# One program per engine instead of four blocks, and the neighbour sum moved to VectorE: a graph layer kernel on one core

**Profiler page.** How to read it: one execution, slowest core, us unless ns; L and a number is a source line. 1 busy time by engine, 2 the same in 40 slices (tenths; PEclk the granted TensorE clock), 3 DMA queues, 4 the chain that set the end, 5 groups by cost and what they waited for, 6 DMA issues and landing times. The chain is left out here.

```text
span 1024.5 us, 13553 instructions
## 1 busy us (share of the span) xinstructions
PE 701.5 (68%) x3025; PEld 464.3 (45%) x3026; DVE 709.2 (69%) x2868; ACT 337.7 (33%) x1481; POOL 397.3 (39%) x458
## 2 busy tenths in 40 slices
PE   1267866878677786768767787776527776777675
PEld 1034433544344443444444444544316665666564
DVE  5657676766766677766766667666237788778876
ACT  1023343343434334343433334334312222322222
POOL 0032323223232323223232232323077777777770
PEclk9978899888998889988898878887658889888878
DMA  9999999999999999999999999991034445545541
GB/s 299 414 422 419 422 422 422 423 425 422 423 420 425 419 418 422 421 405 396 421 422 409 401 415 405 411 407 62 27 106 119 133 128 144 140 133 132 139 127 49
DMA packets 70000, 321.94 MB, mean 314 GB/s; under 512 B 14498, under 2 KB 48721, under 8 KB 53536
## 3 DMA queue, kind: packets, MB, share of 16 engines
q1 hardware_dynamic: 44160, 293.88, 70.7%
q0 software_dynamic: 15360, 17.46, 7.4%
q10 hardware_dynamic: 10400, 9.74, 2.9%
HBM read 312.57 MB, written 17.07 MB: 322 GB/s over the span
## 5 line engine op out<-in xcount | busy, mean ns | idle before, releaser
L690 PE MATMUL p_pack<-big,pack_w 128*128 128x512 fp8e5 x1024 | 305.9, 450 | 165.6 <-DMA big<-in_adj_dram 148.8
L297 POOL DMA_INDIRECT h0g<-h_table,nbr x192 | 191.8, 999 | 473.3 <-ACT nbr L532 387.7
L690 PEld LDWEIGHTS p_pack<-big,pack_w 128*128 128x128 fp8e5 x1024 | 102.9, 106 | 313.7 <-issue 234.6
L917 POOL DMA_INDIRECT big<-row_table,lists x192 | 196.7, 1024 | 82.2 <-issue 56.7
L366 DVE MAX8 tops<-p_pack 128x8 f32<-128x256 f32 x128 | 48.9, 423 | 154.8 <-PE p_pack L690 154.8
L496 ACT ACTIVATE nbr<-keys 128x2 uint32<-128x2 f32 x64 | 13.0, 203 | 363.7 <-DVE keys L401 363.7
L957 PE MATMUL p_u<-big,ident 128*128 128x256 f32 x288 | 95.2, 480 | 51.6 <-DVE big L1086 51.6
L957 PEld LDWEIGHTS p_u<-big,ident 128*128 128x128 f32 x288 | 68.2, 245 | 67.2 <-DVE big L1086 54.8
L655 PE MATMUL p_u<-wselfT,hT 128*128 128x256 f32 x256 | 77.9, 434 | 0.0
L677 PE MATMUL p_row<-w_gat_and_heads,gT 128*128 128x264 f32 x256 | 69.8, 396 | 0.6 <-ACT rows L585 0.6
L1065 DVE TENSOR_TENSOR big<-big,p_pack 128x768 f32<-128x768 f32 x64 | 58.2, 949 | 1.1
(11 more groups left out here) (146 smaller groups left out, 1359.3 us busy)
## 6 DMA issues: line engine op xcount, KB each, us to landing
big<-in_adj_dram SPq DMA_DIRECT2D x128, 2048.0 KB, 18.3
row_table<-rows ACTq DMA_DIRECT2D x64, 132.0 KB, 9.5
big<-row_table SPq DMA_DIRECT2D x32, 264.0 KB, 3.1
x_rows<-in_x_dram SPq DMA_DIRECT2D x8, 1024.0 KB, 12.9
out_dram<-big SPq DMA_DIRECT2D x32, 256.0 KB, 3.1
h0g<-h_table,nbr POOLq DMA_INDIRECT x192, 6.2
big<-row_table,lists POOLq DMA_INDIRECT x192, 2.8
big<-in_L_gnn_w_self_dram ACTq DMA_DIRECT2D x1, 256.0 KB, 4.9
```

Of the source, the lines that this page charges most:

```text
L297: nc.gpsimd.indirect_dma_start(out=h0g[r][:, j:j + 1], out_offset=None, in_=h0_dram[:, :], in_offset=bass.IndirectOffsetOnAxis(ap=nbr[r][: ...
L690: last = nc.tensor.matmul(p_pack[:], pack_w[:, block_no, :], low_bytes(n % HALVES)[:, i, :], start=(block_no == 0), stop=(block_no == BLOC ...
L917: nc.gpsimd.indirect_dma_start(out=dst, out_offset=None, in_=row_dram[:, :], in_offset=bass.IndirectOffsetOnAxis(ap=lists[r][:, a, j:j + 1 ...
```

**Starting point.**

| | us |
|---|---|
| median of 3 runs | 1025.8 |
| lowest and highest | 1025.42, 1026.38 |
| the profiled execution's own time | 1026.31 |
| its span, first to last instruction | 1024.5 |

**Task.**

```python
h = jnp.maximum(_layernorm(x, axis=-1), 0.0)
# first layer: s = adj @ h[:, 0]
x = x + relu(h @ w_self.T + s[:, None] * jnp.sum(w_neigh, axis=1)[None, :])
h = jnp.maximum(_layernorm(x, axis=-1), 0.0)
# second layer: 4 heads, a node looks at its neighbours and itself
Wh = (h @ W).reshape(n, 4, 64)
e = leaky_relu(sl[:, None] + sr[None, :])      # sl, sr: Wh times a_l, a_r
alpha = softmax(where(adj + eye > 0, e, -inf))
x = x + elu(einsum('nhm,mhd->nhd', alpha, Wh))
```

**Patch.** The bodies of the blocks become functions, one for each engine and part (`vector_fill_lists`, `vector_redo_dense_sums`, `vector_attend_tiles`, `vector_redo_dense_rows` and so on), and one block calls an engine's four functions after each other. Nothing then waits at the end of a part but what waits for a semaphore:

- SP and GpSimd wait, ahead of the attention part, until `tiles_listed` has come, read `dense_count`, wait for `d_done` if it is over zero, and wait for all 64 row DMAs. ScalarE's own wait for them goes.
- The sums of the flags move from the start of part 2 into TensorE's loop, in the step of the last tile's `turn_first`, ahead of `first_product` of tile 62.
- `sum_neighbours`, `svec`, `junk` and `s_summed` go. VectorE adds the two direct neighbours and the extras in one operation. GpSimd's clearing of `h0g` waits for that operation of three tiles earlier; ScalarE's `list_neighbours` waits for `u_ready` of three tiles earlier where it waited for `s_summed`.
- TensorE no longer waits for `h0_copied`; the partition number gets a tile of its own, `part_no`, made by one more GpSimd iota; `h0r` moves in SBUF. The access patterns of `adj`, `row_table` and `out` are written through `rearrange` and name the same bytes in the same rows.

```diff
@@ GpSimd, gather
-                        wait_alone(pool, s_summed, t - RING + 1)
-                        wait_alone(pool, u_ready, t - RING + 1)
+                    wait_alone(pool, upd_step, (t - RING) * UPD + 1)
@@ VectorE, update
                 wait_alone(dve, u_ready, t + 1)
-                    dve.wait_ge(s_summed, t + 1)
-                    step(nc.vector.tensor_tensor(stot[r][:], svec[r][:], p_first[:, D:D + 1], ALU.add), 1)
+                dve.wait_ge(h0_in[r], (k + 1) * 16 * OWN)
+                step(nc.vector.scalar_tensor_tensor(stot[r][:], h0g[r][:, 0:1], h0g[r][:, 1:2], p_first[:, D:D + 1],
+                                                    ALU.add, ALU.add), 1)
@@ ScalarE
-                        wait_alone(act, s_summed, t - RING + 1)
+                    wait_alone(act, u_ready, t - RING + 1)
...
-                def sum_neighbours(k, r):
-                    act.wait_ge(h0_in[r], k * 16 * OWN + 16 * OWN)
-                        act.wait_ge(upd_step, (t - RING) * UPD + 1)
-                    nc.scalar.activation(junk[:], h0g[r][:, 0:DIRECT], ACT.Copy, accum_out=svec[r][:]).then_inc(s_summed, 1)
...
-                for r in range(RING):
-                    act.wait_ge(row_out[r], 16 * len(range(r, TILES, RING)))
@@ TensorE
-                pe.wait_ge(h0_copied, 1)
+            def sum_flags(k, r):
+                if num(k, r) != TILES - 1:
+                    return
+                pe.wait_ge(flagged, TILES)
+                nc.tensor.matmul(p_cnt[:, 0:TILES], ones[:], flags_all[:], start=True, stop=True)
+                nc.tensor.matmul(p_cnt[:, TILES:2 * TILES], ones[:], extra_all[:], start=True, stop=True
+                                 ).then_inc(flags_summed, 1)
+            run(pe, (spread_extras, 2), (turn_first, 3), (sum_flags, 3), (first_product, 4), (turn_second, 5), (table_product, 6),
+                (pack_first, 0), (first_places, 1), (pack_second, 0))
@@ between the parts
+        def all_rows_written(eng):
+            for r in range(RING):
+                eng.wait_ge(row_out[r], 16 * len(range(r, TILES, RING)))
+
+        def dense_rows_written(eng):
+
+            eng.wait_ge(tiles_listed, 1)
+            with eng.If(eng.value_load(dense_count[0:1, 0:1], min_val=0, max_val=TILES) > 0):
+                eng.wait_ge(d_done, 1)
@@ GpSimd, attention (SP has the same two lines)
+            dense_rows_written(pool)
+            all_rows_written(pool)
+            run_pairs(pool, (gather, 0))
@@ the one block
+            @block.vector
+            def _(dve):
+                vector_fill_lists(dve)
+                vector_redo_dense_sums(dve)
+                vector_attend_tiles(dve)
+                vector_redo_dense_rows(dve)
```

More of the change, by code:

```diff
@@ L706, in preln_gnn_gat_kernel, with sync_fill_lists, load @@
-        tiles_listed, list_step, flags_summed = sem("tiles_listed"), sem("list_step"), sem("flags_summed")
+        def sync_fill_lists(sp):
+            for c in range(TILES // XCH):
+                sp.dma_start(X[:, c * XCH:(c + 1) * XCH, :], x_tiles[:, c * XCH:(c + 1) * XCH, :]
+                             ).then_inc(x_in[c], 16)
+            def load(k, r):
+                for s in range(2):
+                    n = 2 * num(k, r) + s
+                    if n >= HALVES:
+                        sp.wait_ge(unloaded, n + 1 - HALVES)
+                    elif n == HALVES - 1:
+                        sp.wait_ge(vs_copied, 1)
+                        sp.wait_ge(w_copied, 2)
+                        sp.wait_ge(wa_step, 4 * DC)
+                    sp.dma_start(A[n % HALVES], adj_tiles[:, num(k, r), s * HALF:(s + 1) * HALF]
+                                 ).then_inc(adj_in[n % HALVES], 16)
+            run(sp, (load, 0))
@@ L707, in preln_gnn_gat_kernel @@
+        tiles_listed, list_step, d_done = sem("tiles_listed"), sem("list_step"), sem("d_done")
         d_free, d_in, d_h, d_hT, d_hT_copied, d_u = (sem(f"d_{n}") for n in ("free", "in", "h", "hT", "hT_copied", "u"))
@@ L845, in preln_gnn_gat_kernel @@
         mixed, low_step, res_ready, added = (sem(n) for n in ("mixed", "low_step", "res_ready", "added"))
-        num, later_round, run = steps(RING2, PAIRS)
+        pair_no, later_pair, run_pairs = steps(RING2, PAIRS)
         lists = [sb(f"lists{i}", [P, 2, OWN], U32) for i in range(RING2)]
@@ new lines, in gpsimd_attend_tiles, with gather @@
+        def gpsimd_attend_tiles(pool):
+            def gather(k, r):
+                t = pair_no(k, r)
+                wait_alone(pool, lists_ready, t * 2 + 2)
+                if later_pair(k):
+                    wait_alone(pool, mixed, t - RING2 + 1)
+                for a in range(2):
+                    for j in range(OWN):
+                        dst = E[r][:, a, :] if j == DIRECT else G[r][:, a, j + 1, :]
+                        nc.gpsimd.indirect_dma_start(
+                            out=dst, out_offset=None, in_=row_dram[:, :],
+                            in_offset=bass.IndirectOffsetOnAxis(ap=lists[r][:, a, j:j + 1], axis=0),
+                            bounds_check=N - 1, oob_is_err=False).then_inc(rows_in[r], 16)
+            dense_rows_written(pool)
+            all_rows_written(pool)
+            run_pairs(pool, (gather, 0))
```

1473 lines of the change are left out of this document (724 added, 749 removed).

**Predicted.** Adjacency loading bounds the list part, POOL's gathers pace the attention part, and the gap between is a serial chain. Terms 0.85 + 6.05 + 0.5 + 0.8 = 8.2 us; 1025.8 - 8.2 = 1017.6 us, range 1015.3 to 1021.2 us.

**Effect.** New time over old: 0.9929, so faster.

The median of three runs is 1019.01 us (1017.70 to 1020.76) against 1025.8 us; the ratio is 0.9929, 95% interval 0.9909 to 0.9949. The profiled execution took 1017.70 us with a span of 1015.9 us. The forecast was 1017.6 us, 8.2 us faster. Run again beside the kernel before, in ten runs against 28, the medians were 1017.14 and 1026.11 us, ratio 0.9917 (0.9896 to 0.9938), which on 1025.8 us is 8.5 us.

The account below looks back on a forecast made before the run.

Parts of the forecast that it names:

- The list loop, 0: In the list part, bound by loading the adjacency, the changed operations and waits gain and lose nothing: 0 us.
- the slower rival: List loop: ScalarE's new wait for `u_ready` makes every tile pay, 12.8 us at 0.2 us each, 1030.4 us; chance 0.04.
- The last tiles, 0.85: List part's last tiles: VectorE's waits for ScalarE's sum go, less the flag sums' cost; 0.85 us earlier.
- The rival that the flag sums eat the tail: Last tiles: TensorE's flag sums stand fully in the path, 1.1 us later instead of 0.85 earlier, 1019.6 us; chance 0.17.
- From the last row to the first gather, 6.05: Between list and attention parts: the chain of block ends and readings shortens, so the first gather starts 6.05 us earlier.
- Both paths: To the first gather: rows landing, then gather at 737.8 us; ScalarE's reading and lists, then gather at 737.75 us.
- The rival of the dear branch: Before the first gather: ScalarE's reading and jump take the whole 2.98 us, gather 2.0 us later, 1019.6 us; chance 0.12.
- The first gather, 0.5: Start of attention part: with VectorE's penalty table filled earlier, the first gather takes about 1.0, not 1.63 us; 0.5 us won.
- The stream, 0 with 1.5 us either way: Attention part's gathers: delays of 5.6 us in all may fall otherwise; a quarter allowed, 1.5 us either way.
- The end, 0.8: After SP's wait for the last output: block ends and waiting for the other engines go; 0.8 us won.
- That the change doesn't do what it says: Attention part: its end hangs on something other than the gathers' start, only 0.8 us won, 1025.0 us; chance 0.04.
- the signs that were to show the prediction wrong: Last `unloaded` half at another time, first gather starting after 740, or gathers' mean distance moving from 1.33 us.

Follow-up runs that it names:

- again: The changed kernel run again unchanged, as a second profiled execution; median 1017.14 us in ten runs.
- sum_back: The changed kernel with ScalarE's sum of the two direct neighbours put back; median 1020.05 us, ratio 0.9937.
- list_block: The changed kernel with a block end put back behind the list part alone; 1028.82 us in one execution.
- lists_late: The changed kernel with eight copies that serve nothing on ScalarE ahead of its first lists; the span ended at 1023.0 us.
- dense_block: The changed kernel with a block end put back ahead of the attention part alone; 3.88 us from the last row DMA's issue to the first gather.
- map_first: The changed kernel with VectorE's map of the last tile's extras ahead of the update of tile 60; 1018.84 us, ratio 0.9928.

**Why the prediction was right, and where not.**

*The list loop, 0.* It held. TensorE waited 141.8 us in 63 times for adjacency halves from 60 to 700 us, 146.4 before, and on the page ScalarE's busy time fell from 337.7 to 329.3 us. ScalarE's new wait for `u_ready` made nothing late, so the slower rival didn't come about.

*The last tiles, 0.85.* The mechanism and the size were right: from tile 61 to 63 the updates take 6.46 us, 7.52 before, 1.06 us won, inside the 0.6 to 1.24 for tile 63; the runs split it into 1.42 for the sum and -0.37 for the flag sums. With a faster table product in between it was 5.94 us in `again`, 1.58 won, so the agreement is partly luck. The rival that the flag sums eat the tail took their price, 1.09 us, from rows at a granted clock of 0.50; between two tiles they ran at 1.00, 719.54 to 720.10, 0.56 us, part of which TensorE would have waited anyway. What came behind was not foreseen. The second norm of tile 63 started 0.35 us behind VectorE's last number before (728.98 and 0.16, then 729.49) and 0.71 us behind it now (726.11 and 0.16, then 726.98), since tile 61's row DMA on ScalarE is in front of it, as it was before, and didn't come earlier by as much as the number did: 0.36 us given back. And the last two table products took 1.06 and 1.97 us, at a granted clock of 1.00 and 0.54, not 1.71 and 2.10 at 0.58 and 0.50: 0.78 us won by chance. 1.06 - 0.36 + 0.78 = 1.48, about the 1.44 of the table.

*From the last row to the first gather, 6.05.* 5.67. Both paths were right and about equally late, as worked out: with rows last it was 2.63 us (`sum_back`), with lists last 2.91. The term that was too small is the reading on ScalarE: from the end of the DMA's issue, 732.27, to the first list, 733.62, 1.35 us, where I took 1.0 of a possible 2.98. The rival of the dear branch falls with that number, and 2.60 us for two readings in `list_block` agree.

*The first gather, 0.5.* 0.63, all of it, and by the cause that was named. The Trainium skill (SBUF — State Buffer, "SBUF: two separate sides") lets a VectorE operation with two SBUF inputs block a GpSimd one that reads SBUF; by that rule the gather counts as one that does. The runs agree: with one input moved to PSUM the long gathers beside it went. The other way round they show little: where gather and subtraction start together, the subtraction takes 0.72 to 0.76 us in place of 0.68 and doesn't wait for the gather's 1.00.

*The stream, 0 with 1.5 us either way.* This is the step that failed. Without the first gather's 0.63 us the stream lost 1.83 us, beyond the allowance. The changed kernel's 192 gathers take 197.9 us on the page, 6.3 over 192 x 0.998; before it was 196.7, 4.9 over 192 x 0.999, of which 0.63 were the first. Over the kernels that keep the subtraction as it was the distance from first to last was 251.4 to 256.8 us, a width of 5.4. The mechanism stood in the prediction, but the allowance was a quarter of the 5.6 us it worked out; in fact these delays came to 5.1 us before, 6.3 after, and from 2.6 to 8.0 in the other kernels that keep the subtraction. All of it comes and goes with how VectorE's operations fall against the gathers: in all fourteen profiles the distance from first to last gather less what the gathers took over 0.998 us is 248.8 to 249.1 us.

*The end, 0.8.* 0.6: 1.05 us behind SP's wait, 0.44 lost in it, which nothing in the trace before showed; the load of instructions beside the landing is the one thing found that goes with it.

*The sum.* Without the first line's 1.86 us the profiled pair shows 6.7 us, not 8.2: 1.7 less from the stream with its first gather, 0.4 less from the reading and 0.2 from the end, against 0.6 more from the tail and 0.2 behind the last gather. The pack's clock made up for that in the profiled execution. So the 1018.1 us forecast for it and the 1017.7 measured agree closer than the terms do. That the change doesn't do what it says is refuted by `lists_late`: 5.2 us of delay at the start of the gathers are 5.2 us there, and the part behind is 280.2 us against 281.1. Of the signs that were to show the prediction wrong none came: the last half of the adjacency was there 0.24 us earlier, the first gather started at 734.84, and the gathers' mean distance was 1.335 us, 1.329 before.

**What to carry to other kernels.**

A block end cost little by the meeting itself here (0.24 us in `dense_block`); it cost by what it forbade to run side by side. Look for small serial steps behind it (here a list, then a reading, then another reading) and for work that could be done while one engine is still finishing, and price those. Where the pace is set by gathers, look at which VectorE operation is running when a gather starts: one with both inputs in SBUF holds it up unless the two start together, and moving one input to PSUM was worth 5 us here, beside the 8.5 of the whole change. And compare a step by the distance between two rows around it: a profiled time can agree with a forecast because a stretch that nobody touched was lucky.

**What the runs showed of the hardware.**

- A gather that starts while VectorE runs a `tensor_tensor` with two SBUF inputs takes longer by what is left of that operation less 0.13 us: 0.96, 0.76, 0.60 and 0.35 us left gave 0.83, 0.63, 0.46 and 0.23 us. A `scalar_tensor_tensor` with two SBUF inputs does the same: 0.27 us left gave 0.14 in `map_first`. A gather that starts just behind the operation's start is not held up. For a `tensor_tensor` the border lies near 0.04 us, and L1088 is then a few hundredths longer (0.72 to 0.76 us for 0.68). For a `scalar_tensor_tensor` it lies lower: L1023 of `map_first` held a gather up that came 0.02 us behind its start, L992 of `dense_block` didn't hold up the one of 1.00 us that came 0.01 us behind. Beside VectorE operations of which none had two SBUF inputs no gather took over 1.03 us.
- The granted clock of the last pack was 0.50 in one execution and 1.00 in another, after the same wait for the same DMA (2.42 and 2.65 us), and two executions of one program differed by 0.9 us in it. What TensorE does in the tail goes with that: from the last sort to the last row DMA the same program took 20.2 us in `again` and 22.1 us in the first profile. That the clock alone makes this scatter is argued; filling TensorE's gaps to hold the clock wasn't tried.
- SP's wait for the last output ended 2.6 us after its issue in every kernel with one block at the end, and 2.15 us after it in every one whose last part has a block of its own. In the first a load of instructions of 8 KB stands beside the landing, in the second it comes later; that it is the cause is argued.
